# Attention's order re-planned: other durations, a shrinking lead of the maxima, six score banks in the last step

## The chip, the core and the metric

The kernel runs on one core of one Trainium2 chip. A core has a matrix engine (PE, with its weight loads shown apart as PEld), a vector engine (DVE), a scalar engine (ACT), a fourth general engine (POOL), and DMA queues that SP and POOL fill. Each engine works through its own list of instructions in order, and waits on semaphores for the others. Results of PE go to eight banks of PSUM, 128 x 512 values each; DVE or ACT empty them. The metric is the device time of one execution in microseconds; lower is better.

## The reference, cut to what matters

The whole is a stack of layers on x of shape (1, 2048, 128): half a mixture-of-experts layer, a state-space layer, again experts, an MLP, causal attention, and the same MLP again. The change touches the attention alone:

```python
q, k, v = rope(proj(Wq)), rope(proj(Wk)), proj(Wv)      # 16 heads of 8
scores = jnp.einsum('bhqd,bhkd->bhqk', q, k) / math.sqrt(D_K)
scores = jnp.where(causal, scores, -jnp.inf)
attn = jax.nn.softmax(scores, axis=-1)
ctx = jnp.einsum('bhqk,bhkd->bhqd', attn, v)
x = x + ctx @ Wo.T
```

## The kernel before, in words

The 2048 tokens are four chunks of 512 (`NC`, `CH`), the 16 heads four groups of four (`NG`, `G`). Attention runs in 16 steps (`STEPS`): step s handles the queries of chunk c = s // 4 for head group s % 4. Scores are made twice.

The first time is for the row maxima (stage `max`): for each head, each block of 128 queries and each chunk of keys PE makes a 128 x 512 product (L1813; L1815 adds the causal mask on the diagonal), and DVE reduces it to one number per row (L1510). There are 16 (c + 1) of them in a step, which is `n_max[s]`: 16, 32, 48, 64. When those of a step are done, three short DVE instructions (`tops`, L1518 to L1522) join them, PE turns them into rows, DVE copies these (`rows`, L1529), and POOL sends them by two DMAs into two extra rows of the query operand (L1001). So the maximum is subtracted by the score's own matmul.

The second time is for the weights (stage `score`): for each tile of 128 keys and each head PE makes the transposed 128 x 512 score (L1834, mask L1836), and ACT takes its exponential into one of eight slots of `prob` (L1222). Per tile of keys and four heads there is one `value` (L1851, eight matmuls), which accumulates in bank 3 over the step; so `prob` holds two tiles. At the step's end DVE evicts bank 3 (`evict`, L1537, into `cu`); the next step's first `value` waits for that. `finish`, and per chunk `ctx` and `wo`, turn it into the layer's output. There are also 16 (c + 1) scores in a step.

What runs in which order is found at build time by a planner (class `Plan`). The code asks for stages in an order of priority; `settle` then plays the work through with a cost in ns for each engine's part (`stage_jobs`, `late_jobs`): at each moment an engine takes, of the jobs whose inputs are ready, the one asked for first, and PE takes a job only if a bank of its pool is free. The order that results becomes the fixed instruction list of each engine, and the bank numbers with it. A cost has the engine's time and, as a further number, a lag until others see the result; a bank comes free after both and a hop of 90 ns. These costs only order the work; they don't enter the instructions.

Scores use banks 0 to 2 (`SCORE`), `value` bank 3, maxima banks 4 to 6 (`MAXES`), small work banks 6 and 7 (`SIDE`). How maxima and scores are mixed is set in the loop over steps (L617 to L644): at the beginning of step s all its maxima and a part `LEAD` (0.45) of those of step s + 1 have been asked for, and with each score of the step some more, evenly, so that at its end all of step s + 1 and the part `LEAD` of step s + 2 have been. Before step 0, while the first MLP still runs, `begin` asks for 16 + 0.45 x 16 = 23 of them. Step 15 has no maxima beside it. The second MLP follows the attention.

Of the kernel before, what the change touches and what calls it, by code (L numbers as in the profile page):

```python
# [22 lines left out]
TPC = CH // P  # L23
# [6 lines left out]
G = 4  # L30
NG = NH // G
STEPS = NC * NG
# [4 lines left out]
PARTS = 3  # L37
PAIRS = [(a, b) for a in range(PARTS) for b in range(PARTS)]
KR = len(PAIRS) * DK
LEAD = 0.45  # L40
MR = 2
QS, PR = 4, 8

# [15 lines left out]

ANY = tuple(range(8))  # L60
SCORE, VALUE, MAXES, SIDE = (0, 1, 2), 3, (4, 5, 6), (6, 7)
FGS = 4
LOADS = PARTS
Q = 4
# [8 lines left out]
PE, DVE, SCA, GPS, SPQ = "tensor", "vector", "scalar", "gpsimd", "sync"  # L73
# [6 lines left out]
class Plan:  # L80
# [19 lines left out]
    def add(self, stage, *args, banks=()):  # L100
# [7 lines left out]
        if stage in ("glu", "hid", "down"):  # L108
            self.fg_slot[key] = self.n_fg % FGS
            self.fg_before[key] = self.fg_user.get(self.n_fg % FGS)  # L110
            self.fg_user[self.n_fg % FGS] = key
            self.n_fg += 1
# [232 lines left out]
def late_jobs(plan, key, *a):  # L345
# [5 lines left out]
    if stage in ("glu", "hid", "down"):  # L351
# [7 lines left out]
        if stage == "hid":  # L359
            k, ob = a[2:]  # L360
# [15 lines left out]
    if stage == "proj2":  # L376
        c, what, k = a
# [15 lines left out]
    if stage == "loadq":  # L393
        s, = a
        free = [(PE, ("value", s - QS, TPC * ((s - QS) // NG + 1) - 1))] if s >= QS else []
# [3 lines left out]
    if stage == "max":  # L399
        s, hh, t, k = a  # L400
        n = min(CH, P * (TPC * (s // NG) + t + 1) - CH * k)
        return [(PE, 4 + 0.42 * n + (59 if k == s // NG else 0), [(SPQ, ("loadq", s)), (SPQ, ("loadk", k)), *behind]),
                (DVE, 1.04 * n + 147, [(PE, key)] + ([(DVE, ("tops", s - 2))] if s >= 2 else []), 0, [key + (0,)])]
    if stage == "tops":
        s, = a
        return [(DVE, 700, [(DVE, ("max", s, hh, t, k)) for hh in range(G) for t in range(TPC) for k in range(s // NG + 1)])]
    if stage == "rows":
        s, = a
        return [(PE, 450, [(DVE, ("tops", s))]), (DVE, 450, [(PE, key)] + ([(GPS, ("rows", s - 2))] if s >= 2 else []), 0, [key + (0,)]),
                (GPS, 1100, [(DVE, key)], 1800)]  # L410
    if stage == "score":
        s, k, hh = a
        c, tile = s // NG, plan.tile_number[s, k]
        n = CH - max(0, k - TPC * c) * P
        free = [(PE, ("value", *plan.tiles[tile - PR // G]))] if tile >= PR // G else [("phase", 1)]
        return [(PE, 4 + 0.42 * n + (59 if k >= TPC * c else 0), [(GPS, ("rows", s)), *behind] + [(SPQ, ("ones", q)) for q in range(c + 1)]),
                (SCA, 0.845 * n + 169, [(PE, key)] + free, 0, [key + (0,)])]
    if stage == "value":
        s, k = a
        c = s // NG  # L420
        n = CH - max(0, k - TPC * c) * P
        after = [(DVE, ("evict", s - 1))] if s and not k else []
        return [(PE, 55 + 1.86 * n, [(SCA, ("score", s, k, hh)) for hh in range(G)] + [(SCA, ("val", k // TPC)), *behind, *after])]
    if stage == "evict":
        s, = a
        return [(DVE, 690, [("phase", 1), (PE, ("value", s, TPC * (s // NG + 1) - 1))] + ([(PE, ("finish", s - 1))] if s else []))]
    if stage == "finish":
        s, = a
        c, g = divmod(s, NG)
        free = [(PE, ("ctx", c - 1))] if g == 0 and c else []  # L430
        return [(PE, 600, [(DVE, ("evict", s)), *free]), (DVE, 700, [(PE, key)], 0, [key + (0,)])]
    if stage == "ctx":
        c, = a
        free = [(PE, ("wo", c - 1))] if c else []
# [40 lines left out]
def split_steps():  # L475
    return [[("ebias", (r,), ())] for r in range(EBIAS)]


def conv_steps():
    one = lambda stage, banks=(): [(stage, (), banks)]  # L480
    return [one("conv_in", (ANY,)), one("reverse", (ANY,)), one("state", (ANY,)), one("scan"), one("toeplitz", (ANY,)), one("conv_out"), one("tokens", (ANY,)), one("spread", (ANY,))]
# [32 lines left out]
    return steps + [one("val", banks=(pool,))]  # L514


def max_steps():
    pending = []
    for s in range(STEPS):
        n = 0  # L520
        for hh in range(G):
            for t in range(TPC):
                for k in range(s // NG + 1):
                    yield pending + [("max", (s, hh, t, k), (MAXES,))]
                    pending = [("rows", (s - 1,), (SIDE,))] if n == 1 and s else []
                    n += 1
        pending = [("tops", (s,), ())]
    yield pending + [("rows", (STEPS - 1,), (SIDE,))]


def make_plan():
    plan = Plan()
    plan.wave([(1, split_steps())] + [(LAG * c, moe_steps(0, c) + front_steps(c)) for c in range(NC)] + [(5 * LAG, param_steps())])
    for segment in conv_steps():
        plan.run(segment)
    mlp = {c: iter(mlp_steps(0, c, ANY)) for c in range(NC)}
    plan.wave([(LAG * c, tail_steps(c) + moe_steps(1, c) + ([next(mlp[c]) for _ in range(MLP_IN - 1)] if c < 2 else [])) for c in range(NC)])
    plan.wave([(0, check_steps())])
    plan.add("scales")
    plan.barrier(0)  # L540

    top = max_steps()
    taken = [0]
    n_max = [G * TPC * (s // NG + 1) for s in range(STEPS)]

    def maxima(n):
        while taken[0] < n:
            segment = next(top, None)
            if segment is None:
                return  # L550
            plan.run(segment)
            taken[0] += 1

    def begin():
        for c in range(2):
            plan.add("rope", c - 2)
        first, second = prepare_steps(0, ANY), prepare_steps(1, ANY)
        for a, b in zip(first[:5], second[:5]):
            for segment in (a, b):
                plan.run(segment)  # L560
                yield
        for segment in first[5:]:
            plan.run(segment)
            yield
        plan.add("loadq", 0)
        plan.add("loadq", 1)
        for segment in second[5:]:
            plan.run(segment)
            yield
        for n in range(int(n_max[0] + LEAD * n_max[1])):  # L570
            maxima(n + 1)
            yield

    def go(steps, c, n, beside, per_step):
        for _ in range(n):
            segment = next(steps[c], None)
            if segment is not None:
                plan.run(segment)
            if c >= NC - 2:
                for _ in range(per_step):  # L580
                    next(beside, None)

    def mlps(steps, beside, per_step):
        for first in range(0, NC, 2):
            cs = (first, first + 1)
            for c in cs + cs:
                go(steps, c, HB, beside, per_step)
            ahead = [c for _ in range(MLP_IN) for c in (first + 2, first + 3)] if first + 2 < NC else []
            for c in cs:
                for _ in range(HB):  # L590
                    go(steps, c, 1, beside, per_step)
                    if ahead:
                        plan.run(next(steps[ahead.pop(0)]))
            for c in ahead:
                plan.run(next(steps[c]))
            for n in (1, 1):
                for c in cs:
                    go(steps, c, n, beside, per_step)
        for _ in beside:
            pass  # L600

    for c in (0, 1):
        plan.run(next(mlp[c]))
    mlps(mlp, begin(), 2)
    plan.barrier(1)

    mlp = {c: iter(mlp_steps(1, c, ANY, (7,) if c < 2 else ANY)) for c in range(NC)}

    def tail(s):
        c, g = divmod(s, NG)  # L610
        yield [("finish", (s,), (SIDE,))]
        if g == NG - 1:
            yield [("ctx", (c,), (SIDE,))]
            yield [("wo", (c,), (SIDE,))]

    last = iter(())
    for s in range(STEPS):  # L617
        c, g = divmod(s, NG)
        n_tiles = TPC * (c + 1)
        if g == 0:  # L620
            jobs = iter(prepare_steps(c + 2, SIDE) if c + 2 < NC else ())
        if s == STEPS - 2:
            jobs = (next(mlp[q]) for _ in range(MLP_IN) for q in (0, 1))
        if s + 2 < STEPS:
            plan.add("loadq", s + 2)
            if g == NG - 1:
                for segment in jobs:
                    plan.run(segment)
        ahead = lambda s: sum(n_max[:s + 1]) + LEAD * n_max[min(s + 1, STEPS - 1)]
        for k in range(n_tiles):  # L630
            for hh in range(G):
                if hh == 2 and k > 0:
                    plan.add("value", s, k - 1)
                plan.add("score", s, k, hh, banks=(SCORE,))
                part = (k * G + hh + 1) / (G * n_tiles)
                maxima((1 - part) * ahead(s) + part * ahead(s + 1) if part < 1 else ahead(s + 1))
            plan.run(next(jobs, []))
            if k > 0:
                plan.run(next(last, []))
        plan.add("value", s, n_tiles - 1)  # L640
        for segment in last:
            plan.run(segment)
        plan.add("evict", s)
        last = tail(s)  # L644
    for segment in last:
        plan.run(segment)
    plan.barrier(2)
    mlps(mlp, iter(()), 0)
    plan.settle()
    return plan  # L650
# [1299 lines left out]
```

## Time and profile before

| | us |
|---|---|
| median of three runs (878.72 to 879.28) | 879.19 |
| the profiled execution | 875.99 |
| its span, first to last instruction | 874.2 |
| PE busy | 817.8 (94%) |
| DVE busy | 636.8 (73%) |
| ACT busy | 523.8 (60%) |
| attention: from the end of phase 1 to step 15's eviction | 277.9 to 772.2 |
| the second MLP | from 778 on |

Times in the views are us from the span's start. A matmul's record covers its whole passage through the array, and successive ones overlap; what one costs is better read from the chain of work that ended last, in which each piece runs to the start of the next. On DVE and ACT too a record is a little longer than the distance to the next one when the engine is full. PEclk is the granted clock of PE as a share of its full 2.4 GHz; its other level is 1.2 GHz, 0.50.

### The profile page before, as it was taken

To read this page: it belongs to the slowest core of one execution; us is meant where nothing else is said; L and a number is where in the kernel's file an instruction comes from. 1 tells how busy PE (TensorE), PEld (TensorE's weight loads), DVE (VectorE), ACT (ScalarE), POOL (GpSimd) and SP (SyncE) were. 2 spreads that over 40 slices of the span, in tenths; PEclk is the share of its full clock that TensorE was granted. 3 is DMA by queue.
4 is the path that set the end of the run, shared out by engine and by line. 5 is a ranking of instruction groups with operands and counts; after the bars stand their busy time and mean duration, and the time that the engine had idled before them with its cause. 6 is when DMAs were issued, how large, how long until landed. Compare 5 with 4: busy or idle time off the path is not lost.

```text
span 874.2 us, 14654 instructions
## 1 busy us (share of the span) xinstructions
PE 817.8 (94%) x4862; PEld 420.5 (48%) x4862; DVE 636.8 (73%) x1488; ACT 523.8 (60%) x1082; POOL 202.3 (23%) x276
## 2 busy tenths in 40 slices
PE   5988999898899999999999999999999998889997
PEld 3545765676576454443333343333333322257776
DVE  6785598746747889888979888988888860047563
ACT  4654355576573463666536666654767677758675
POOL 3799468602440130220000000000000000012020
PEclk9999999999899999999969999998999999999999
DMA  6202310100053113010030000000000000000000
GB/s 190 67 10 61 122 49 9 55 2 1 23 148 96 38 47 87 17 41 11 14 69 1 15 9 8 14 2 14 2 1 1 2 1 1 0 2 2 25 3 25
DMA packets 20318, 28.14 MB, mean 32 GB/s; under 512 B 3805, under 2 KB 14557, under 8 KB 19809
## 3 DMA queue, kind: packets, MB, share of 16 engines
q1 hardware_dynamic: 18338, 26.74, 10.4%
q8 instruction: 51, 0.84, 0.4%
q14 instruction: 33, 0.27, 0.1%
q10 hardware_dynamic: 872, 0.16, 0.1%
q0 software_dynamic: 1024, 0.13, 0.1%
HBM read 19.80 MB, written 4.21 MB: 27 GB/s over the span
## 4 chain that ended last, share of the span: by engine, by line
PE 73%; DVE 9%; POOL 8%; issue 3%; ACT 3%; DMA 2%; ACTq 0%; DVEq 0%; POOLq 0%; SPq 0%
PE psum L1740 18%; PE psum L1851 16%; PE psum L1813 14%; PE psum L1834 13%; ACT prob L1222 2%; DVE mpart L1510 2%; PE psum L1797 2%; PE psum L1588 2%; POOL normed L952 1%; PE psum L1836 1%; PE psum L1815 1%; DVE xn L1286 1%; POOL half L940 1%; POOL X L943 1%; POOL rest L932 1%
## 5 line engine op out<-in xcount | busy, mean ns | idle before, releaser
L1222 ACT ACTIVATE prob<-psum 128x512 f32<-128x512 f32 (+3 forms) x640 | 297.0, 537 | 180.7 <-PE psum L1834 94.8
L1510 DVE TENSOR_REDUCE mpart<-psum 128x1 f32<-128x512 f32 (+3 forms) x640 | 351.0, 603 | 53.4 <-PE psum L1813 30.5
L1851 PE MATMUL psum<-prob,vaug 128*9 128x512 f32 (+3 forms) x1280 | 155.1, 538 | 0.2 <-DVE cu L1537 0.2
L1740 PE MATMUL psum<-hidH,fw 128*128 128x512 f32 x288 | 117.2, 407 | 4.3 <-issue 3.8
L1740 PE MATMUL psum<-hidL,fw 128*128 128x512 f32 x288 | 114.1, 396 | 0.0
L1485 DVE TENSOR_TENSOR hidL<-fg,hidH 128x512 fp32r<-128x512 f32 x64 | 44.4, 696 | 60.8 <-ACT hidH L1183 60.8
L1813 PE MATMUL psum<-ks_early,qs_early 72*128 72x512 bf16 (+1 forms) x224 | 78.2, 374 | 4.6 <-DVE mpart L1510 2.1
L1834 PE MATMUL psum<-qs_early,ks_early 74*128 74x512 bf16 (+3 forms) x224 | 75.4, 369 | 3.8 <-DMA qs_early<-mrow 1.5
L1813 PE MATMUL psum<-ks_early,qs_late 72*128 72x512 bf16 (+1 forms) x224 | 76.4, 359 | 0.6 <-DMA qs_late<-part_rows 0.4
L1834 PE MATMUL psum<-qs_late,ks_early 74*128 74x512 bf16 (+3 forms) x224 | 70.1, 359 | 3.3 <-ACT prob L1222 2.4
L1588 PE MATMUL psum<-mw,XT 128*128 128x512 f32 x128 | 66.3, 600 | 0.0
L979 POOL TENSOR_TENSOR hidL<-fg,hidH 128x512 fp32r<-128x512 f32 x24 | 31.2, 1303 | 150.5 <-ACT hidH L1156 150.5
L1740 PEld LDWEIGHTS psum<-hidH,fw 128*128 128x128 f32 x288 | 54.2, 188 | 20.9 <-issue 8.4
L1181 ACT ACTIVATE fg<-psum,cols 128x512 f32<-128x512 f32 x64 | 44.0, 687 | 31.4 <-PE psum L1740 31.4
L1740 PEld LDWEIGHTS psum<-hidL,fw 128*128 128x128 f32 x288 | 54.2, 188 | 13.6 <-issue 1.2
L1815 PE MATMUL psum<-mask_qk,identb 128*128 128x128 bf16 x256 | 55.9, 222 | 0.0
L1001 POOL DMA_DIRECT2D qs_early<-mrow x16 | 8.6, 542 | 199.5 <-DVE mrow L1529 199.5
L1836 PE MATMUL psum<-mask_kq,identb 128*128 128x128 bf16 x256 | 53.5, 220 | 0.0
L1001 POOL DMA_DIRECT2D qs_late<-mrow x16 | 8.5, 535 | 182.7 <-DVE mrow L1529 182.7
L1537 DVE COPY cu<-psum 128x512 f32<-128x512 f32 x16 | 10.9, 684 | 52.9 <-PE psum L1851 52.6
L1813 PEld LDWEIGHTS psum<-ks_early,qs_early 72*128 72x128 bf16 x224 | 20.9, 99 | 53.8 <-issue 33.1
L1851 PEld LDWEIGHTS psum<-prob,vaug 128*9 128x9 f32 x1280 | 22.9, 88 | 46.1 <-ACT prob L1222 21.2
(189 smaller groups left out, 1279.8 us busy)
## 6 DMA issues: line engine op xcount, KB each, us to landing
fraw<-in_mlp_w SPq DMA_DIRECT2D x11, 256.0 KB, 2.8
fw<-fraw SPq DMA_DIRECT2D x11, 256.0 KB, 2.3
qs_early<-part_rows SPq DMA_DIRECT2D x24, 96.0 KB
ks_early<-part_rows SPq DMA_DIRECT2D x6, 384.0 KB
qs_late<-part_rows SPq DMA_DIRECT2D x24, 96.0 KB
ks_late<-part_rows SPq DMA_DIRECT2D x6, 384.0 KB
rope<-in_rope SPq DMA_DIRECT2D x8, 256.0 KB, 3.7
part_rows<-qparts SPq DMA_DIRECT2D x12, 128.0 KB, 2.9
```

Of the source, the lines that this page charges most:

```text
L979: e.tensor_tensor(hidL[:, 0, c % 2, ob, :], fg[:, gk, :], hidH[:, 0, c % 2, ob, :].bitcast(F32), ALU.subtract).then_inc(sem["keep_low"], 1)
L1181: e.activation(fg[:, gk, :], psum[:, b, :], ACT.Gelu, scale=col(f"h{k}_s", ob)).then_inc(read[b], 1)
L1222: e.activation(prob[:, slot, lo:CH], psum[:, b, lo:CH], ACT.Exp, scale=SCALE).then_inc(read[b], 1)
L1485: e.tensor_tensor(hidL[:, k % 2, c % 2, ob, :], fg[:, gk, :], hidH[:, k % 2, c % 2, ob, :].bitcast(F32), ALU.subtract).then_inc(sem["hid_l ...
L1510: e.tensor_reduce(mpart[:, s % 2, hh, t, k:k + 1], psum[:, b, 0:n], AX.X, ALU.max).then_inc(read[b], 1)
L1588: e.matmul(psum[:, b, :], XT[:, c, tcol(t)], mw[:, CH * h:CH * (h + 1)], start=False, stop=True).then_inc(filled[b], 1)
L1740: m = e.matmul(psum[:, b, :], wt, act, start=i == 0, stop=i == n - 1)
L1813: i = e.matmul(psum[:, b, 0:n], qs[s % QS][0:KR, hh, tcol(t)], ks[k][0:KR, h, 0:n], start=True, stop=k != c)
L1815: i = e.matmul(psum[:, b, n - P:n], identb[:], mask_qk[:], start=False, stop=True)
L1834: i = e.matmul(psum[:, b, lo:CH], ks[k // TPC][:, h, tcol(k % TPC)], qs[s % QS][:, hh, lo:CH], start=True, stop=not diag)
L1836: i = e.matmul(psum[:, b, lo:lo + P], identb[:], mask_kq[:], start=False, stop=True)
L1851: i = e.matmul(psum[32 * hh:32 * hh + DK + 1, b, lo:CH], vaug[:, k, G * g + hh, :], prob[:, slot, lo:CH], start=k == 0, stop=last, skip_gr ...
```

## The change

Three things change, all of them in the planner's inputs. The costs: a `max` takes DVE 1.04 n + 66 ns and its bank is free 80 ns later (before: 1.04 n + 147 in one); `tops` 1200 (700); the landing of `rows` 2500 (1800); a `score` takes ACT 0.845 n + 110 and 60 later (0.845 n + 169). The lead: instead of 0.45 throughout, 0.45 at step 0 falling evenly to 0.25 at step 15. The banks: the scores of step 15 may use banks 4 to 6 as well. Instructions, their number and their operands stay, but for the numbers of the banks and for the filler matmuls that the planner puts into long gaps of PE.

```diff
-LEAD = 0.45
+LEAD, LEAD_END = 0.45, 0.25
...
+LAST = SCORE + MAXES
...
-                (DVE, 1.04 * n + 147, [(PE, key)] + ([(DVE, ("tops", s - 2))] if s >= 2 else []), 0, [key + (0,)])]
+                (DVE, 1.04 * n + 66, [(PE, key)] + ([(DVE, ("tops", s - 2))] if s >= 2 else []), 80, [key + (0,)])]
...
-        return [(DVE, 700, [(DVE, ("max", s, hh, t, k)) for hh in range(G) for t in range(TPC) for k in range(s // NG + 1)])]
+        return [(DVE, 1200, [(DVE, ("max", s, hh, t, k)) for hh in range(G) for t in range(TPC) for k in range(s // NG + 1)])]
...
-                (GPS, 1100, [(DVE, key)], 1800)]
+                (GPS, 1100, [(DVE, key)], 2500)]
...
-                (SCA, 0.845 * n + 169, [(PE, key)] + free, 0, [key + (0,)])]
+                (SCA, 0.845 * n + 110, [(PE, key)] + free, 60, [key + (0,)])]
...
+def lead(s):
+    return LEAD + (LEAD_END - LEAD) * s / (STEPS - 1)
...
-        for n in range(int(n_max[0] + LEAD * n_max[1])):
+        for n in range(int(n_max[0] + lead(0) * n_max[1])):
...
-        ahead = lambda s: sum(n_max[:s + 1]) + LEAD * n_max[min(s + 1, STEPS - 1)]
+        ahead = lambda s: sum(n_max[:s + 1]) + lead(s) * n_max[min(s + 1, STEPS - 1)]
...
-                plan.add("score", s, k, hh, banks=(SCORE,))
+                plan.add("score", s, k, hh, banks=(SCORE if s < STEPS - 1 else LAST,))
```

## Rows read from the trace of the kernel before

**Rows 1.** Windows: start:end, length, busy us (instructions) per engine, PEclk, DMA share, GB/s.
```profile
417.60:451.30 33.70, 31.55 (x184) 11.89 (x184) 28.72 (x57) 14.62 (x32) 1.03 (x2) 0.85 0.22 49
...
599.30:646.10 46.80, 46.76 (x299) 16.55 (x299) 39.17 (x73) 28.31 (x59) 1.03 (x2) 0.94 0.01 2
646.10:691.10 45.00, 44.65 (x299) 15.70 (x298) 38.80 (x72) 31.31 (x65) 1.03 (x2) 1.00 0.00 1
...
716.00:733.10 17.10, 15.36 (x115) 4.93 (x114) 1.00 (x6) 12.98 (x31) 1.03 (x2) 1.00 0.01 2
733.10:772.20 39.10, 34.45 (x211) 9.46 (x210) 1.24 (x4) 29.91 (x63) 0.00 (x0) 1.00 0.00 1
```

**Rows 2.** Chain that ended last, by line: 646.1 to 691.1, then 733.1 to 772.2.
```profile
by line: PE psum L1851 31.8%; PE psum L1813 30.5%; PE psum L1834 29.8%; ACT prob L1222 2.7%; PE psum L1836 2.1%; PE psum L1815 1.8%; PE psum L1860 1.0%; issue 0.5%; PE psum L1823 0.5%; ACTq L1221 0.1%
...
by line: PE psum L1851 42.6%; PE psum L1834 26.4%; ACT prob L1222 20.9%; issue 4.3%; DVE cu L1537 1.8%; PE psum L1860 1.6%; PE psum L1836 1.4%; PE psum L1719 0.8%; ACTq L1221 0.6%
```

**Rows 3.** Timeline (start, us, engine, what): last `tops`, step 15's first scores, last evictions.
```profile
716.15 0.22 DVE L1518 TENSOR_REDUCE mall<-mpart 128x16 f32<-128x64 f32 x1
...
731.73 0.86 PE L1834 MATMUL psum<-qs_late,ks_early 74*128 74x512 bf16 x2
...
733.09 0.69 DVE L1537 COPY cu<-psum 128x512 f32<-128x512 f32 x1 [15.24 <-PE psum L1851]
...
772.19 0.69 DVE L1537 COPY cu<-psum 128x512 f32<-128x512 f32 x1 [37.02 <-PE psum L1851]
```

**Rows 4.** Pieces of the chain in the last step (start, us, what), one tile.
```profile
746.30 0.34 PE psum L1834
...
746.72 0.61 ACT prob L1222
...
747.37 0.39 PE psum L1834
747.76 1.12 PE psum L1851 x8
```

**Rows 5.** Timeline of ACT in the last step.
```profile
739.46 1.57 ACT L1222 ACTIVATE prob<-psum 128x512 f32<-128x512 f32 x3
...
746.72 2.06 ACT L1222 ACTIVATE prob<-psum 128x512 f32<-128x512 f32 x4 [0.52 <-PE psum L1834]
749.30 2.07 ACT L1222 ACTIVATE prob<-psum 128x512 f32<-128x512 f32 x4 [0.52 <-PE psum L1834]
```

**Rows 6.** Timeline at step 11's end, DVE and ACT; and four maxima at 703.
```profile
591.67 7.66 DVE L1510 TENSOR_REDUCE mpart<-psum 128x1 f32<-128x512 f32 x14 [0.15 <-PE psum L1815]
...
599.25 0.68 DVE L1537 COPY cu<-psum 128x512 f32<-128x512 f32 x1
...
602.00 1.57 ACT L1222 ACTIVATE prob<-psum 128x512 f32<-128x512 f32 x3 [7.01 <-PE psum L1851]
...
703.61 2.48 DVE L1510 TENSOR_REDUCE mpart<-psum 128x1 f32<-128x512 f32 x4 [0.18 <-PE psum L1813]
```

**Rows 7.** Timeline at step 8's first scores.
```profile
440.95 0.11 PEld L1834 LDWEIGHTS psum<-qs_early,ks_early 74*128 74x128 bf16 x2 [1.41 <-DMA qs_early<-mrow]
```

**Rows 8.** Pieces of the chain in a dense step.
```profile
657.61 0.98 PE psum L1851 x8
658.59 0.32 PE psum L1813
658.91 0.22 PE psum L1834
```

**Rows 9.** Timeline of step 12's rows to its first scores; DMA issues with us to landing.
```profile
581.06 0.22 DVE L1518 TENSOR_REDUCE mall<-mpart 128x16 f32<-128x64 f32 x1
...
583.50 1.03 POOL L1001 DMA_DIRECT2D qs_early<-mrow  x2 [41.36 <-DVE mrow L1529]
...
590.05 0.38 PE L1834 MATMUL psum<-qs_early,ks_early 74*128 74x512 bf16 x1
...
qs_early<-mrow POOLq DMA_DIRECT2D x16, 4.0 KB, 1.8
```

## The prediction

> **What bounds the kernel now.** I read the windows of attention first, one per stage [rows 1]. In a late step with both kinds of work (646.1 to 691.1: 64 row maxima, 64 scores, 16 value products) PE is busy for 44.65 of 45.0 us, DVE for 38.8, ACT for 31.3. The chain of that stretch [rows 2] confirms it: over 90% is PE (L1813 maxima, L1834 scores, L1851 values), ACT 2.7%. So such a step is bound by PE's own work, and an order can win little there. Three places are different.
>
> First, the end. The last maxima are reduced just before the `tops` at 716.15; step 14 ends with its eviction at 733.09 and step 15 with its own at 772.19 [rows 3]. In these 56 us DVE has nothing to do, PE is busy 15.36 of 17.1 and 34.45 of 39.1 us, ACT 12.98 and 29.91 [rows 1]: no engine is full. In the last step's chain ACT stands with 20.9% [rows 2], 8.2 us, and the pieces show a loop [rows 4]: a score (0.34), ACT's exponential that frees a bank (0.61), the fourth score (0.39), the value products (1.12); with hand-overs of 0.12 that is 2.58 us a tile, the distance of ACT's groups too (746.72 to 749.30 [rows 5]). Only three banks hold scores, so the fourth waits for ACT, the values wait for PE, and ACT then has nothing until three new scores are made: 0.52 us a tile.
>
> Second, the passage from step 11 (48 maxima) to step 12 (64). DVE does 14 maxima in a row, 591.67 to 599.33, before step 11's eviction at 599.25, and ACT stands idle 7.01 us [rows 6]. The eviction is late because DVE's fixed order has it behind maxima asked for earlier; step 12's values, then `prob`'s slots, then its scores wait for it. The granted clock fell with it: 0.94 over 46.8 us [rows 1] is 5.6 us at the lower level (1.2 GHz), about 2.8 us of work.
>
> Third, the passage from 7 to 8. PE's queue stands 1.41 us for the DMA that brings the rows of step 8's maxima, until 440.95 [rows 7], and in this window the clock is 0.85 over 33.7 us: 10.1 us at 1.2 GHz, 5.0 us of work [rows 1].
>
> **The change, part by part.** No instruction is added or removed. All four parts change the planned order and the last step's bank numbers. Until phase 1 ends the first 23 maxima stay (lead(0) is 0.45), and mlp2 behind the attention has the same costs: 0 there.
>
> *Six banks for step 15.* The loop opens: all four scores of a tile, and two more, can stand ready while PE does the values. What binds next? ACT: three exponentials take 1.57 us and four 2.06, so 0.49 each, 1.95 a tile [rows 5]. PE: in the dense step the value products take 0.98, the first matmul behind them 0.32, others 0.22 [rows 8]: 0.98 + 0.32 + 3 x 0.22 = 1.96 a tile. Two equal limits meet with some friction; I take 2.05. Twelve periods of full tiles: 12 x (2.58 - 2.05) = 6.4 us. The three narrow tiles and the entry could lose 0.5 each, 1.9 in all; I take half, 0.9. **-7.3 us.** Ends: -9.4 (1.95 a tile, 1.9 for the rest: 12 x 0.63 + 1.9), 0 if the fixed order still places the values ahead of the fourth score. The cover for the banks is that the maxima are over and only one `finish`, `ctx` and `wo` want banks 6 and 7; were it gone, each would hold a score back by a transposition or so, under 1 us in all.
>
> The Trainium skill (TensorE: Matmul & The Clock Gate, section "HAM oscillation — how this bites in real kernels") tells of a kernel in which adding PSUM double-buffering gave no further gain. By that this part is worth nothing and the sum ends 7.3 us higher. The trace speaks against it here.
>
> *Less lead at the end.* lead(14) is 0.45 - 0.20 x 14/15 = 0.263, lead(15) 0.25. The maxima ran out when 55% of step 14's scores were asked; now at (1 - 0.263)/(1 - 0.263 + 0.25) = 75%. So 0.2 x 64, some 12 scores or 3 tiles, leave the stretch of 2.58 us and run beside maxima, where a tile costs PE 1.96: 3 x 0.62 = 1.9. **-1.5**; ends -1.9 and 0.
>
> *Less lead at 11 to 12.* Ahead of step 11's eviction 0.29 x 64 = 18.6 maxima of step 13 are asked instead of 28.8: ten fewer, at 0.60 us each (four in 2.48, the last one's full length included [rows 6]) 6.1 us earlier. Against it: in step 11 now 0.697 x 64 = 44.6 maxima of step 12 have to be done instead of 35.2, so `tops` comes 9.4 x 0.60 = 5.6 us later against the scores. Its rows had 5.5 us to spare (issue over at 584.53, first score at 590.05) and need 1.8 to land [rows 9]: a new wait of about 1.9. **-4.0.** Ends: -9 (7 us of idle ACT less 0.8, and 2.8 of clock), +5 (the wait grows and the clock falls again).
>
> *Less lead elsewhere.* At 7 to 8 the rows come 4.5 maxima (2.7 us) later and the eviction 5.1 (3.1 us) earlier: 0, ends -8 (3.1 and the clock's 5.0) and +3. At step 4 the rows come 1.3 maxima later: **+0.8**. From step 13 on there is room: step 15's `tops` are at 716.15 and its first scores at 731.73 [rows 3], 15.6 us, of which the way from `tops` to the end of the issue takes 3.5 (581.06 to 584.53 [rows 9]) and the landing 1.8; they lose 0.2 of a 42 us step, 8.4: 0.
>
> *The durations.* A max is planned with 598 ns on DVE and 80 ns until its bank is free, instead of 680 in one; a score with 543 and 60, instead of 602. DVE's 0.60 and ACT's 0.49 in the rows [rows 5, 6] say the new numbers are nearer. Where PE is full that moves nothing; where a planned DVE or ACT was too slow (evictions planned too late) it helps what is counted above. The longer `tops` and landing (1200, 2500) place scores a little later in the plan, with maxima in front of them. 0; ends -5 and +5, half of the 1.2 us that ACT holds on the chain of a dense step, over eight such steps, lost or doubled.
>
> Sum: -7.3 - 1.5 - 4.0 + 0.8 = -12.0. The profiled execution took 875.99 (span 874.2); its sum is 864.0. The median of the three runs is 879.19, 3.2 above; I forecast against it: **867.2**.
>
> **Rivals.** *The banks buy nothing* (the skill's case, as a mechanism: PE's queue is in order, and where the plan puts the values before the fourth score that order stays): 867.2 + 7.3 = 874.5. For it: PE is shown 88% busy in the last step. Against: the loop's pieces, in which PE waits for ACT and ACT for PE in turn.
>
> *The row maxima come too late* (slower). With less lead, `tops`, rows and their DMA move towards the scores that need them. Where the issue ends less than 1.8 us before the first score, PE starves; the clock then falls as at 441 us. Steps 4, 8 and 12 would wait 0.8 + 2.7 + 1.9 = 5.4 us, the gain at 12 is gone, two more stretches like that of rows 1 cost 5.0 each: 879.2 - 7.3 - 1.5 + 5.4 + 10 = 885.8. It decides once step 12's rows move by more than 5.5 - 1.8 = 3.7 us without the eviction getting earlier. For it: step 8 waits already. Against: steps 13 to 15 have room, and the same edit brings evictions forward.
>
> *It isn't felt*: the re-planned middle loses to friction what the end gains, 879.
>
> *More than forecast*: both stretches at the lower clock vanish, another 7.8 us: 859.4.
>
> **How the numbers follow.** Forecast (861 to 871.5) 0.56; partly, the end alone (871.5 to 874) 0.06; the banks buy nothing (about 874.5) 0.14; more 0.08; not felt 0.06; rows too late 0.10. The range 859 to 875 leaves out the last two and the edge of the others, under 2 in 10. Within 0.2% (1.8 us) is about what a measurement here can't tell from no change: faster 0.84, same 0.06, slower 0.10.
>
> **What would show it.** Right: ACT's groups in the last step merge, a tile takes about 2.05 us, step 15 is 31 to 33 us from eviction to eviction instead of 39.1; the last `tops` stands some 10 us before the end of step 14 instead of 17.0, with about 16 of its scores behind it instead of 29; the eviction of step 11 stands behind few maxima. Wrong: the fourth score still waits for ACT; PE waits for `mrow` loads at steps 4, 8 or 12 longer than 1.4 us; more of attention at the lower clock than before.

## The result, and the profile after

The changed kernel takes 858.25 us (median of four, 853.69 to 860.88) against 879.24 for the kernel before (878.72 to 885.31): a ratio of 0.976 [0.973, 0.979], 21 us. The forecast was 867.2 and its range 859 to 875: the direction is right, the size is not, and the median lies 0.75 us below the range. The profiled execution took 860.88, 15.1 less than that of before, where the sum said 12.0.

The windows of attention after (columns as in [rows 1]): the passage from step 7 to 8, then from step 11's eviction on two dense steps, the end of step 14 (from the last `tops`), and step 15.

```profile
421.00:452.30 31.30, 30.06 (x187) 11.46 (x186) 27.98 (x55) 16.25 (x36) 1.03 (x2) 0.89 0.16 43
...
597.50:641.70 44.20, 44.20 (x302) 16.20 (x301) 38.24 (x72) 28.80 (x60) 1.03 (x2) 1.00 0.01 4
641.70:685.50 43.80, 43.70 (x295) 15.71 (x293) 37.99 (x71) 30.85 (x64) 1.03 (x2) 1.00 0.01 1
...
718.50:727.90 9.40, 8.90 (x79) 3.25 (x78) 0.99 (x5) 6.78 (x19) 1.03 (x2) 1.00 0.01 2
727.90:757.10 29.20, 29.20 (x210) 8.36 (x209) 1.23 (x3) 28.38 (x63) 0.00 (x0) 1.00 0.01 1
```

Step 15 took 39.1 us with PE busy for 34.45; now it takes 29.20 and PE is busy in all of it. Step 12 has the full clock (1.00 instead of 0.94). The chain of step 15 by line, and four of its pieces, where [rows 4] had a loop through ACT:

```profile
by line: PE psum L1856 49.2%; PE psum L1839 46.3%; PE psum L1841 3.2%; PE psum L1865 1.5%; PE psum L1724 1.1%
...
738.34 0.97 PE psum L1839 x4
739.30 0.98 PE psum L1856 x8
740.28 0.97 PE psum L1839 x4
741.25 0.97 PE psum L1856 x8
```

ACT is off the chain (20.9% in [rows 2]). Four scores take 0.97, eight value products 0.98: 1.95 us a tile instead of 2.58. ACT's own timeline, [rows 5] before, is one run of 62 exponentials:

```profile
726.72 28.70 ACT L1227 ACTIVATE prob<-psum 128x128 f32<-128x128 f32 x62 [0.53 <-PE psum L1841]
```

The two passages, [rows 6] and [rows 7] before, in the timeline (start, us, engine, what, and in brackets the idle time ahead of it with what ended it). The line at 592.24 is the last `value` of step 11; the fence below has the same for the kernel before.

```profile
447.03 0.10 PEld L1839 LDWEIGHTS psum<-qs_early,ks_early 74*128 74x128 bf16 x1 [0.92 <-DMA qs_early<-mrow]
...
447.74 0.60 ACT L1227 ACTIVATE prob<-psum 128x512 f32<-128x512 f32 x1 [5.41 <-PE psum L1839]
...
589.38 8.24 DVE L1515 TENSOR_REDUCE mpart<-psum 128x1 f32<-128x512 f32 x14 [0.47 <-PE psum L1818]
...
592.24 0.71 PE L1856 MATMUL psum<-prob,vaug 128*9 128x128 f32 x8
...
597.53 0.68 DVE L1542 COPY cu<-psum 128x512 f32<-128x512 f32 x1
...
599.38 1.57 ACT L1227 ACTIVATE prob<-psum 128x512 f32<-128x512 f32 x3 [1.77 <-PE psum L1856]
```

```profile
590.85 0.41 PE L1851 MATMUL psum<-prob,vaug 128*9 128x128 f32 x8
```

PE still waits for the rows of step 8 (0.92 us instead of 1.41). A run of 14 maxima leads up to step 11's eviction as before, but the last `value` no longer ends ahead of the run (591.26, the run from 591.67 on): it ends inside it, at 592.95. So 7 maxima instead of 14 start between that product and the eviction, which comes 4.6 us behind it instead of 8.0, and ACT is idle for 1.77 us instead of 7.01.

Below, stretches are told from the start of one step's eviction to that of another, since these points don't move with the lead (the points of `tops` do). They are differences of start times in each kernel's timeline; in brackets the time at 1.2 GHz within. All are profiled executions.

| stretch, by steps | before | after | after again | lead alone | durations alone | after, lead 0.45 | max at passages | fillers | late lead |
|---|---|---|---|---|---|---|---|---|---|
| run's name | | | e_same | e_lead | e_costs | e_no_lead | e_pass | e_fill | e_late |
| 0 to 3 | 49.1 (0) | 50.5 (0.3) | 50.6 (0.6) | 49.8 (2.3) | 48.3 (1.2) | 48.3 (1.6) | 49.4 (3.4) | 50.3 (3.4) | 48.8 (1.4) |
| 3 to 8 | 145.6 (13.7) | 143.7 (23.5) | 136.3 (6.2) | 151.8 (28.4) | 137.9 (5.7) | 137.7 (5.2) | 136.8 (0) | 142.2 (0) | 137.8 (5.5) |
| 8 to 11 | 111.7 (0.7) | 106.9 (0) | 106.9 (0) | 109.6 (0) | 108.9 (0) | 108.9 (0) | 109.7 (0) | 111.7 (0) | 108.5 (0) |
| 11 to 12 | 46.9 (6.1) | 44.2 (0) | 44.2 (0) | 44.0 (0) | 43.7 (0) | 43.7 (0) | 43.5 (0) | 44.3 (0) | 41.6 (0) |
| 12 to 14 | 87.0 (0) | 86.2 (0) | 86.2 (0) | 87.0 (0) | 86.0 (0) | 86.0 (0) | 87.0 (0) | 87.0 (0) | 86.1 (0) |
| 14 to 15 | 39.1 (0) | 29.2 (0) | 29.2 (0) | 39.1 (0) | 38.9 (0) | 29.2 (0) | 39.1 (0) | 39.1 (0) | 29.2 (0) |

So step 15 gives 9.9 us, the passage at 12 some 2.7, the stretch from 8 to 11 another 4.8 and 12 to 14 0.8. The stretch with the passage at 8 gives 1.9 in this execution. Ahead of that 3.5 are lost up to step 0's eviction (292.9 to 296.4) and 1.4 in steps 0 to 3, which leaves the 15.1. The 3.5 are not shown to come from the change: the six banks alone (e_banks), which touch step 15 only, reach step 0's eviction at 297.2, and e_same at 294.8.

### The profile page after: what moved, and what is told of

Read it like the earlier page. It is cut to its first block, busy times and chain, and to the rows that moved or that the text cites. A ratio compares the mean times of both kernels' runs of the same rounds, so it can differ in the third digit from the quotient of the medians.

```text
span 859.1 us, 14664 instructions
## 1 busy us (share of the span) xinstructions
PE 808.1 (94%) x4864; PEld 421.8 (49%) x4870; DVE 637.7 (74%) x1488; ACT 525.2 (61%) x1082; POOL 202.0 (24%) x276
## 3 DMA queue, kind: packets, MB, share of 16 engines
q1 hardware_dynamic: 18338, 26.74, 10.6%
## 4 chain that ended last, share of the span: by engine, by line
PE 74%; DVE 10%; POOL 8%; issue 3%; DMA 2%; ACT 1%; POOLq 0%; ACTq 0%; SPq 0%; DVEq 0%
PE psum L1745 17%; PE psum L1856 16%; PE psum L1839 15%; PE psum L1818 14%; PE psum L1593 2%; DVE xn L1291 2%; PE psum L1841 2%; PE psum L1802 2%; DVE mpart L1515 2%; PE psum L1820 2%; POOL normed L957 2%; DVE fg L1480 1%; POOL half L945 1%; POOL X L948 1%; POOL rest L937 1%
## 5 line engine op out<-in xcount | busy, mean ns | idle before, releaser
L1856 PE MATMUL psum<-prob,vaug 128*9 128x512 f32 (+3 forms) x1280 | 151.2, 539 | 0.0
L1839 PE MATMUL psum<-qs_early,ks_early 74*128 74x512 bf16 (+3 forms) x224 | 81.4, 379 | 1.5 <-ACT prob L1227 1.0
L1818 PE MATMUL psum<-ks_early,qs_late 72*128 72x512 bf16 (+1 forms) x224 | 79.1, 358 | 2.3 <-DMA qs_late<-part_rows 1.2
L1745 PEld LDWEIGHTS psum<-hidL,fw 128*128 128x128 f32 x288 | 54.5, 189 | 13.7 <-issue 1.2
L1841 PE MATMUL psum<-mask_kq,identb 128*128 128x128 bf16 x256 | 54.2, 220 | 0.0
L1839 PEld LDWEIGHTS psum<-qs_early,ks_early 74*128 74x128 bf16 x224 | 22.5, 101 | 48.1 <-issue 29.7
L1856 PEld LDWEIGHTS psum<-prob,vaug 128*9 128x9 f32 x1280 | 20.5, 88 | 44.3 <-issue 23.4
```

Source lines behind the costliest of these rows:

```text
L1745: m = e.matmul(psum[:, b, :], wt, act, start=i == 0, stop=i == n - 1)
L1818: i = e.matmul(psum[:, b, 0:n], qs[s % QS][0:KR, hh, tcol(t)], ks[k][0:KR, h, 0:n], start=True, stop=k != c)
L1839: i = e.matmul(psum[:, b, lo:CH], ks[k // TPC][:, h, tcol(k % TPC)], qs[s % QS][:, hh, lo:CH], start=True, stop=not diag)
L1841: i = e.matmul(psum[:, b, lo:lo + P], identb[:], mask_kq[:], start=False, stop=True)
L1856: i = e.matmul(psum[32 * hh:32 * hh + DK + 1, b, lo:CH], vaug[:, k, G * g + hh, :], prob[:, slot, lo:CH], start=k == 0, stop=last, skip_gr ...
```

## The experiments

Every ratio is against the kernel before on the same chip, with its 95% interval. No experiment leaves out any of the computation.

### The changed kernel once more

> The changed kernel once more, unaltered, for how far executions of one kernel lie apart. Theory (the clock): the time of an execution follows the share of it that PE spends at 1.2 GHz, so that a mean granted clock of 0.99 goes with about 853 to 855 us and 0.98 with 857 to 861; the median lies near 858. Rival (my prediction's offset): executions scatter by under 1 us, and the median is about 3 us above the profiled one, 862 to 864.

Measured: 856.69 (851.96 to 861.91, six executions), 0.975 [0.971, 0.979]. The two shortest times have the highest granted clock, averaged over the execution: 851.96 and 852.51 at 0.988; 857.19 and 858.81 lie at 0.982, 856.18 and 861.91 at 0.980. So the clock tells the two groups apart, but not the 5.7 us within the second. The profiled execution was the fastest; beside that of after, in which the same instructions run in the same order, the windows of the passage to step 8 read (after first, then e_same):

```profile
440.70:446.70 6.00, 5.24 (x37) 1.82 (x36) 5.70 (x15) 0.83 (x4) 1.03 (x2) 0.91 0.08 22
446.70:457.70 11.00, 10.67 (x35) 3.85 (x35) 7.04 (x13) 5.64 (x10) 0.00 (x0) 0.50 0.55 124
```

```profile
439.00:445.00 6.00, 4.88 (x36) 1.79 (x36) 5.70 (x15) 0.81 (x4) 1.03 (x2) 1.00 0.08 25
445.00:456.00 11.00, 10.96 (x70) 4.10 (x70) 10.84 (x22) 7.21 (x15) 0.00 (x0) 1.00 0.57 123
```

PE has gaps in the first six us of both (the 0.91 of the first is the last us, where the clock has fallen). In one execution the eleven us behind them run at 1.2 GHz and hold 35 matmuls, in the other at 2.4 GHz and hold 70. The order of the changed kernel thus leaves a passage at which the clock falls in some executions only, and that is 7.4 us between evictions 3 and 8.

### One part of the change alone

Six banks alone (the lead at 0.45, the old costs):

```diff
+LAST = SCORE + MAXES
-                plan.add("score", s, k, hh, banks=(SCORE,))
+                plan.add("score", s, k, hh, banks=(SCORE if s < STEPS - 1 else LAST,))
```

> The kernel before with the last step's six banks alone. Theory: the order before step 15 stays as it was, and the step takes 29 to 31 us from eviction to eviction instead of 39.1, so 869 to 871 us. Rival (the banks need the new cost of a score to be used): the values stay ahead of the fourth score, 879.

Measured: 868.9, 0.988 [0.986, 0.991], 10.2 us. The evictions of steps 14 and 15, and ACT between them:

```profile
734.73 28.53 ACT L1227 ACTIVATE prob<-psum 128x128 f32<-128x128 f32 x61
735.73 0.69 DVE L1542 COPY cu<-psum 128x512 f32<-128x512 f32 x1 [15.19 <-PE psum L1856]
...
764.96 0.69 DVE L1542 COPY cu<-psum 128x512 f32<-128x512 f32 x1 [27.14 <-PE psum L1856]
```

29.2 us from one to the other, as in the whole change: this part does all of step 15, by itself.

The falling lead alone (`LEAD, LEAD_END = 0.45, 0.25` and `lead(s)` as in the change):

> The kernel before with the falling lead alone. Theory: evictions at 7 to 8 and 11 to 12 come earlier and step 14's end is shorter, 5 us less, 873 to 876 us. Rival (the rows come too late): 880 to 886. Second rival (the lead alone moves nothing, since old costs keep the order): 878 to 880.

Measured: 879.58, 0.999 [0.997, 1.002]: nothing. The windows of the passages to steps 4, 8 and 12, and the first score of step 8:

```profile
342.50:356.00 13.50, 13.46 (x46) 4.29 (x47) 8.14 (x15) 5.54 (x10) 0.00 (x0) 0.50 0.44 88
448.50:465.00 16.50, 14.26 (x47) 4.91 (x49) 9.96 (x18) 6.13 (x11) 0.00 (x0) 0.50 0.36 84
606.20:616.20 10.00, 9.67 (x64) 4.25 (x65) 9.19 (x19) 4.72 (x9) 0.00 (x0) 1.00 0.01 2
```

```profile
451.78 1.04 PE L1839 MATMUL psum<-qs_early,ks_early 74*128 74x512 bf16 x2 [2.24 <-DMA qs_early<-mrow]
```

Both things that the prediction weighed happen. The passage at 12 keeps its clock and steps 11 to 12 take 2.9 us less. The rows of step 8 come later, PE waits 2.24 us for them, and two stretches at 1.2 GHz, at steps 4 and 8, hold 28.4 us between evictions 3 and 8 instead of 13.7: 6.2 us more. This is the slower rival's mechanism, and it eats the gain. The evictions didn't move as forecast: that of step 11 still has 14 maxima between itself and the last `value`, that of step 7 has 17 instead of 20.

The new durations alone (the four cost lines of the change):

> The kernel before with the measured durations alone. Theory of my prediction: within 5 us of before, 874 to 884. Rival (the durations are what shortens the stretch from step 8 to 14, where the profile of after gained 13 us from the eviction of step 4 to that of step 14): 868 to 873 us.

Measured: 862.81, 0.982 [0.979, 0.985]: 16.3 us, the largest part, and more than even the rival had. Windows at the passages to 4, 8 and 12:

```profile
343.50:350.00 6.50, 6.36 (x22) 1.83 (x23) 4.43 (x9) 3.36 (x6) 0.97 (x1) 0.50 0.79 166
439.00:456.00 17.00, 15.89 (x103) 6.14 (x103) 16.89 (x34) 8.11 (x19) 1.03 (x2) 1.00 0.44 86
591.40:601.40 10.00, 9.71 (x66) 4.29 (x67) 9.95 (x20) 4.95 (x10) 0.00 (x0) 1.00 0.03 11
```

The stretches at 8 and 12 are gone, with one of 6.8 us at step 4 in their place.

### One part taken back

The change with the lead at 0.45 (`LEAD_END = 0.45`):

> The changed kernel with the lead left at 0.45: durations and six banks. Theory (durations and banks each do their part, the lead nothing): 16.3 and 10.2 us add up, 852 to 854 us. Rival (the lead is needed beside the durations): 857 to 861, as the changed kernel or slower.

Measured: 857.01, 0.974 [0.970, 0.978], about the changed kernel's ratio: the lead is worth nothing in company too. The 852 to 854 of the parts added up were missed. In the table it takes 2.0 us from steps 8 to 11 and adds 2.2 to steps 0 to 3.

The change with the old costs:

> The changed kernel with the old durations: falling lead and six banks. Theory (parts add up; banks 10, lead 0): 868 to 871 us, so that the durations carry 12 of the 22 us in company. Rival (the lead pays once the banks take up its end, as I predicted): 863 to 867.

Measured: 868.61, 0.986 [0.980, 0.992], 10.6 us: what the banks give alone. Passages to 8 and 12:

```profile
449.20:466.00 16.80, 14.55 (x47) 4.91 (x50) 10.25 (x18) 6.14 (x11) 0.00 (x0) 0.50 0.35 81
602.80:612.80 10.00, 9.86 (x33) 3.38 (x31) 7.83 (x14) 3.90 (x8) 0.00 (x0) 0.50 0.04 15
```

Banks and durations one by one give 10.2 + 16.3 = 26.5, together 22.5 (e_no_lead). With some 2 to 4 us of uncertainty on each, that they add up is neither shown nor ruled out.

### Which duration

Only the score's cost on ACT (`0.845 * n + 110` and 60):

> The kernel before with only the score's shorter ACT time (543 and 60 instead of 602). Theory (the old plan had ACT too slow, so that a step's last values, and with them its eviction, stood behind too many maxima): most of the 16 us, 864 to 869. Rival (DVE's planned rate is what counts): 876 to 881.

Measured: 882.82, 1.004 [1.000, 1.007]: slower by 3.3 us, hardly clear of the noise. The theory of the score is refuted.

Only the maximum's cost on DVE (`1.04 * n + 66` and 80):

> The kernel before with only the max's shorter DVE time (598 and 80 instead of 680). Theory of the score (see there): 876 to 881. Rival (planned 0.08 us too slow, DVE was given its maxima 12% too far apart, and lost that at the passages where it is the limit): most of the 16 us, 864 to 869.

Measured: 864.8, 0.984 [0.979, 0.988], 14.8 us: nearly all of the durations' gain. The views of the passage to step 8, before first and then e_max: `tops`, the last score of step 7 (the mask at L1836 or L1841), the first score of step 8.

```profile
434.93 0.20 DVE L1518 TENSOR_REDUCE mall<-mpart 128x16 f32<-128x48 f32 x1
...
435.74 0.22 PE L1836 MATMUL psum<-mask_kq,identb 128*128 128x128 bf16 x1
440.96 0.61 PE L1834 MATMUL psum<-qs_early,ks_early 74*128 74x512 bf16 x2 [1.11 <-DMA qs_early<-mrow]
```

```profile
437.26 0.19 DVE L1523 TENSOR_REDUCE mall<-mpart 128x16 f32<-128x48 f32 x1
...
440.93 0.22 PE L1841 MATMUL psum<-mask_kq,identb 128*128 128x128 bf16 x1
442.61 0.60 PE L1839 MATMUL psum<-qs_early,ks_early 74*128 74x512 bf16 x2
```

From `tops` to the first score it is 6.0 and 5.4 us: the way of the rows. Before, step 7's scores end 0.8 us after `tops`, and for the rest PE has only maxima, at DVE's pace. With the shorter maximum the planner gets `tops` sooner relative to the scores: they end 3.7 us after it, and cover the way. The windows of the two (before, then e_max):

```profile
437.00:441.00 4.00, 2.22 (x10) 0.56 (x9) 4.00 (x9) 0.00 (x0) 1.03 (x2) 1.00 0.14 42
441.00:452.00 11.00, 11.00 (x32) 3.78 (x32) 7.88 (x15) 4.47 (x8) 0.00 (x0) 0.52 0.57 121
```

```profile
437.00:441.00 4.00, 4.00 (x43) 1.95 (x41) 3.93 (x11) 1.88 (x8) 1.03 (x2) 1.00 0.01 2
441.00:452.00 11.00, 10.48 (x61) 3.44 (x58) 10.90 (x21) 5.47 (x12) 0.00 (x0) 1.00 0.54 111
```

The same distance, from `tops` to step 7's last score, goes with the lead as well: -0.6 us with the lead alone, 1.0 in the changed kernel, 3.7 here.

Only `tops` (1200) and the landing (2500):

> The kernel before with only the longer tops (1200) and landing (2500). Both theories above: little, 875 to 882. Third theory (the plan put scores before their rows had landed, so PE stood, and its clock fell): 866 to 872, and no stretch at 1.2 GHz near the passage from step 7 to 8.

Measured: 887.74, 1.009 [1.007, 1.012]: 8.2 us slower, against all three theories. Passages to 8 and 12:

```profile
447.60:464.40 16.80, 15.69 (x53) 5.34 (x53) 10.96 (x21) 6.13 (x11) 0.00 (x0) 0.50 0.36 79
608.00:614.60 6.60, 6.39 (x22) 1.86 (x22) 5.50 (x10) 1.52 (x3) 0.00 (x0) 0.50 0.01 2
```

The three alone add up to -3.3 us (-14.8 + 3.3 + 8.2), together they are worth -16.3: costs of a planner don't add.

### Where in the steps

The maximum's new cost in the steps around the two passages only, and in all other steps:

```diff
-                (DVE, 1.04 * n + 147, [...], 0, [key + (0,)])]
+                (DVE, 1.04 * n + (66 if s in (8, 9, 12, 13) else 147), [...], 80 if s in (8, 9, 12, 13) else 0, [key + (0,)])]
```

> Before with the max's new duration only for the maxima of steps 8, 9, 12 and 13, those that DVE does around the two passages (224 of 640 products). Theory (the gain lies at the passages, where DVE was given work too far apart, ran out of spare time and let PE and its clock drop): most of the 14.8 us, 865 to 869, and no stretch at 1.2 GHz between step 8's tops and step 12's. Rival (an even gain per max): 35% of it, 873 to 875.

> Before with the max's new duration for all maxima but those of steps 8, 9, 12 and 13. Theory of the passages: 2 to 5 us less than before, 875 to 878. Rival (even gain): 65% of 14.8, 869 to 871.

Measured: around the passages 868.0, 0.987 [0.981, 0.992], 11.2 us; everywhere else (`not in`) 882.02, 1.003 [0.9995, 1.006], nothing or a little slower, where the theory of the passages had a gain of 2 to 5 us. The passage to step 8 in the windows, e_pass and then e_rest:

```profile
438.30:455.30 17.00, 15.87 (x107) 6.34 (x105) 16.71 (x37) 7.26 (x18) 1.03 (x2) 1.00 0.50 82
```

```profile
444.40:461.20 16.80, 16.20 (x54) 5.42 (x54) 10.98 (x20) 6.13 (x11) 0.00 (x0) 0.50 0.34 77
```

As many us, twice the matmuls. From eviction 3 to eviction 12 it is 304.2 us before, 289.9 in e_pass, 289.6 in e_max and 304.8 in e_rest: the gain is made at the passages. An even gain in the other steps is small at most. e_rest does take 85.7 us from 12 to 14, as e_max does, instead of 87.0, but it has 28.4 us at 1.2 GHz between evictions 3 and 12 instead of 20.5.

What the maximum's cost moves can be counted in the traces: the maxima that DVE starts between the end of a step's last `value` and its eviction, and the time from step 8's `tops` to step 7's last score.

| | before | e_lead | e_score | e_land | e_rest | e_costs | e_max | e_pass | after |
|---|---|---|---|---|---|---|---|---|---|
| maxima ahead of step 7's eviction | 20 | 17 | 20 | 20 | 20 | 15 | 13 | 15 | 13 |
| maxima ahead of step 11's eviction | 14 | 14 | 20 | 17 | 14 | 8 | 7 | 7 | 7 |
| `tops` of 8 to the last score of 7, us | 0.8 | -0.6 | 0.8 | 0.8 | 0.3 | 3.1 | 3.7 | 2.4 | 1.0 |
| `tops` of 8 to `tops` of 12, us | 146.1 | 150.0 | 150.8 | 151.4 | 146.1 | 137.5 | 137.2 | 138.2 | 144.9 |
| of this at 1.2 GHz, us | 13.7 | 17.1 | 17.1 | 17.1 | 17.1 | 0 | 0 | 0 | 17.1 |

Every kernel with the maximum's new cost at the passages has 7 or 8 maxima ahead of step 11's eviction and at most 15 ahead of step 7's; the others have 14 or more and 17 or more. In these profiles, none of which has added matmuls, the clock holds where 2.4 us or more lie between `tops` and the last score, and falls where it is 0.8 or less; the changed kernel, with 1.0, does either (e_same: 137.7 us, none at 1.2 GHz). There the distance and not the count goes with the clock: the changed kernel has as few maxima ahead of step 7's eviction as e_max.

### Clock or order

The order of before with 29 added matmuls in the gaps of PE at the passages to 8 and 12 (they write bank 7 when it is free, and nobody reads them):

```diff
...
+                    e.wait_ge(read[7], f)
+                    for _ in range(count):
+                        e.matmul(psum[:, 7, 0:P], ident[:], ident[:], start=True, stop=True)
...
```

> The order of before, untouched, with small filler matmuls into bank 7 at the two passages: one ahead of each of the 7 maxima before step 8's first score and of 7 and 9 before the first value of steps 8 and 12, and six more before step 8's first score (29 in all, some 0.25 us each). Theory (what the new duration of a max saves is the clock: in every profile with a stretch at 1.2 GHz there, the time from step 8's tops to step 12's is 145 to 151 us, without 137): no such stretch, 137 to 139 us there, 868 to 872 us in all. Rival (DVE's better use saves it; in e_max DVE is idle 11.4 us there instead of 18.1): the fillers only add work, 878 to 884.

Measured: 871.08 against 876.5, 0.993 [0.991, 0.996]: 5.4 us faster with more work.

```profile
436.10:453.10 17.00, 16.40 (x122) 10.47 (x121) 15.29 (x31) 5.31 (x13) 1.03 (x2) 1.00 0.43 88
```

Both stretches at 1.2 GHz are gone, although the order is that of before (20 and 14 maxima ahead of the evictions). So part of the durations' gain is the clock. Not all of it: from step 8's `tops` to step 12's it is 142.8 us, where the theory had 137 to 139. The rest is order and what the added matmuls cost themselves; an estimate stands under "Open".

The same in the changed kernel, 23 matmuls:

> The changed kernel with fillers of the same kind, 23 in all, at the passages to steps 8 and 12. Theory (its executions lie at 852 to 854 or 859 to 862 because the clock sometimes falls at step 8 and sometimes not): the upper group goes, all executions at 852 to 856. Rival (the scatter has another cause): still spread over 8 us or more, 857 in the middle.

Measured: 855.23 (852.99 to 857.43), 0.975 [0.972, 0.977]. The clock is 0.986 to 0.988 in all five, where four of the changed kernel's six lay at 0.980 to 0.982, and the spread is 4.4 us instead of 10; the ratio hardly moves. The highest is just above the 852 to 856 of the theory.

### A version without the loss

The banks, the maximum's cost alone, and the lead at 0.45 until step 12, 0.25 from step 13 on:

```diff
+def lead(s):
+    return LEAD if s < 13 else LEAD_END
```

> Before with the max's new duration and the six banks, and the lead kept at 0.45 up to step 12 and 0.25 from 13 on; the other old durations stay. Theory (the lead's gain lies at step 14's end, 3 us, and lowering it earlier costs at the passages): 864.8 less 10 for the banks, less 3, 850 to 853 us, with little scatter. Rival (the score's and the landing's new values are needed in company): 856 to 860.

Measured: 851.76 (849.76 to 859.58), 0.972 [0.968, 0.976], the lowest ratio of all, though its interval overlaps that of the changed kernel. The little scatter that was forecast holds for five of six; the one of 859.58 has a clock of 0.981. Step 12 between its evictions, e_late and then e_max, which has the same costs and, up to there, the same lead:

```profile
590.80:632.40 41.60, 41.60 (x286) 14.53 (x286) 33.38 (x62) 28.01 (x59) 1.03 (x2) 1.00 0.01 5
```

```profile
591.20:634.60 43.40, 43.40 (x300) 16.17 (x300) 39.06 (x73) 28.36 (x58) 1.03 (x2) 1.00 0.01 5
```

Eleven instructions fewer on DVE (62 against 73), nearly all of them maxima, and 1.8 us less. The maxima are made up for later, where steps 12 to 14 take 86.1 against e_max's 85.7 us (from its evictions at 634.63 and 720.35): net 1.5. They fill PE's gaps at the end of step 14. The windows from the last `tops` to the eviction, e_late and then e_max:

```profile
709.81:718.56 8.75, 8.25 (x77) 3.03 (x69) 0.98 (x4) 6.15 (x18) 1.03 (x2) 1.00 0.02 4
```

```profile
703.41:720.35 16.94, 15.20 (x114) 4.84 (x114) 0.98 (x4) 12.81 (x31) 1.03 (x2) 1.00 0.01 2
```

PE is idle for 0.50 us there instead of 1.74.

With 13 added matmuls at its passage to step 8:

> e_late with 13 fillers at step 8's passage. Theory: the clock doesn't fall there in the profile of e_max either, so nothing or up to 2 us better than e_late, 848 to 853. Rival (fillers cost their time): 3 us slower than e_late.

Measured: 854.24, 0.974 [0.972, 0.977]: 2.5 us more than without in the medians, whose intervals overlap; between evictions 3 and 12 the profiles show 289.8 against 287.9 us. In both profiles the clock holds at 8 and 12, so none is left to win there, and the matmuls cost their time: the rival. (Its profile has 17.1 us at 1.2 GHz elsewhere, ahead of step 0's eviction and in step 1, which the added matmuls don't touch.)

## Why the prediction was right in direction and wrong in size

**What bounds the kernel: right.** Dense steps are PE's: 43.70 of 43.80 us after, and the stretch 12 to 14 moves by no more than 1.0 us in any kernel of the table. The three places named are where most of it happened; the 4.8 us from 8 to 11 had no term. The passage to 8 was read too short: its 10.1 us at 1.2 GHz are those within a window that ends at 451.3, and the trace has 13.7, so that both stretches before hold 20.5 us, some 10 us of work and not the 7.8 of the rival "more".

**Six banks (-7.3): mechanism right, under-sized.** Step 15 lost 9.9 us, 0.5 beyond the better end. Two terms were too careful: the friction put on the tile (2.05; measured 1.95, the lower of the two limits worked out, 12 x 0.10 = 1.2 us), and the narrow tiles and the entry, which gave some 2.3 (9.9 - 12 x 0.63) and not 0.9. "The banks buy nothing" is refuted by e_banks, by 10.2 us: ACT and PE waited for each other in turn, and more banks ended that. The Trainium skill (TensorE: Matmul & The Clock Gate, section "HAM oscillation — how this bites in real kernels") tells of a kernel to which double-buffered PSUM gave no further gain; here more banks gave 10.2 us, and the measurement decides.

**Less lead at the end (-1.5): right, where it stands alone.** e_late shows net 1.5 us between evictions 11 and 14 (127.7 against 129.2), by the mechanism named: maxima go from step 12 to step 14, where PE's idle time behind the last `tops` falls from 1.74 to 0.50 us. With the evenly falling lead it can't be read off: 12 to 14 is 87.0 with or without it, since maxima move in every step.

**Less lead at 11 to 12 (-4.0): near in number, not in mechanism.** Ten maxima fewer were to stand ahead of step 11's eviction. In e_lead there are 14 as before, and it comes 8.3 us behind the last `value` (8.0 before). What shrank is ACT's wait, from 7.01 to 3.91 us, because step 12's first exponentials start later, and the clock held: 2.9 us. That this comes near 4.0 is luck. The maxima were taken away by the new durations (7 in e_max), which give 3.2 at the same place (46.9 to 43.7), and then the lead adds nothing.

**Less lead elsewhere (+0.8): the step that failed on the costly side.** The wait at step 8 grew (2.24 against 1.41 us), and no earlier eviction made up for it: 14.5 us behind the last `value`, 14.4 before. The price in clock was not in the sum: it stood only in the slower rival, with 0.10. Between evictions 3 and 8 e_lead pays 6.2 us.

**The durations (0): the step that failed most.** "Where PE is full that moves nothing" holds nearly: e_rest gains nothing in all (882.02), 1.3 us from 12 to 14. But the conclusion was drawn from dense steps alone, while the prediction's own first section had found that the passages are set by how DVE's maxima lie against the scores; that is what the planner works out from a maximum's cost. The prediction even had the effect (evictions planned too late), but held that it only helps what the lead was already credited with. Measured, the durations alone give 16.3 us (e_costs) and the maximum's cost alone 14.8, of which the steps around two passages give 11.2 by themselves (e_pass). The bound of 5 us, half of ACT's share in dense steps over eight steps, was worked out in a stretch where the edit does little. The rival "more than forecast" (859.4, both stretches at the lower clock gone) names an event that comes true in some executions (e_same) and not in that of after; it gives no cause for it. The lead alone takes away the stretch at 12 and makes that at 8 longer; the durations take away both.

**The signs.** ACT's groups merged, step 15 fell to 29.2 us (31 to 33 were named), the last `tops` stands 9.3 us before the end of step 14 (some 10), step 11's eviction has 7 maxima ahead of it instead of 14. The last of these came by the durations and not by the lead, for which it was named. One sign of being wrong came true too: the profile of after has 23.8 us of attention at the lower clock against 20.5 before, that of e_same 6.8.

**The offset (+3.2): not a constant.** Executions of one order lie 10 us apart (851.96 to 861.91), in part with the clock. The median minus the profile was 3.2 us before and is -2.6 after (858.25 - 860.88): the profile of after holds the stretch at step 8, that of e_same doesn't.

**What cancelled.** The forecast had -12.0; banks -10, durations -16, lead 0 and an overlap of some 5 us give the measured 21. So the direction came from a term that was near, and the size fell short by one that was counted at nothing. That the median lies only 0.75 us outside the range is partly luck: the 4.7 us credited to the lead, which didn't come, hid as much of the durations' 16.

**Open.** How much of the gain at the passages is clock and how much order can only be estimated. Between evictions 3 and 12 before takes 304.2 us, e_fill 298.2 and e_pass 289.9, the last two without any time at 1.2 GHz. Added matmuls cost some 0.13 us each where the clock holds anyway (13 in e_late_fill: 1.9 us; 23 in e_fill_after against e_same: 290.4 and 287.4), so 29 cost 3.7. By that the clock is worth some 6.0 + 3.7 = 9.7 of the 14.3 us that e_pass gains there, which agrees with half of the 20.5 us at 1.2 GHz, and the better order 4 to 5. e_costs has 14.8 us at 1.2 GHz fewer (20.5 to 5.7), some 7 us of work out of 13.7 there. How the planner gets from a maximum's cost to the fewer maxima ahead of the evictions was not followed. Why the clock falls in some executions of one order and not in others, no run here tells.

## What to carry to other kernels

A planner's costs matter little where an engine is full and much where one stage hands over to the next: look at the hand-overs first, and try each cost alone, since true numbers for some of them can make the order worse as long as others are off. Where one stall has several cures, don't add up their gains. And where a wait of one or two us is followed by a stretch at half the clock, price the stretch, not the wait.

## What the runs showed of the hardware

The same instructions in the same order ran eleven us at 1.2 GHz in one execution and at 2.4 GHz in another, with gaps alike in front (PE busy 5.24 and 4.88 of 6.00 us). Single times of this order scatter by 1% (851.96 to 861.91), in part for that reason: the two at a mean clock of 0.988 are the shortest, the two at 0.980 lie 5.7 us apart.

Twenty-nine matmuls that compute nothing, put into gaps of PE, made the kernel 5.4 us faster where they kept the clock at 2.4 GHz; thirteen where it was kept anyway cost about 2 (1.9 between evictions 3 and 12 of the profiles).

With enough banks ACT's exponentials of 128 x 512 follow each other so closely that 62 of them, the narrow ones included, took 28.70 us as one run, while PE was busy for 29.20 of the step's 29.20 us and ACT for 28.38: two engines nearly full at once for a whole step.
